# Graph network with two attention walks: the sixteen additions of a step set apart in VectorE's order

## Chip, cores, metric

The kernel runs on one core of one Trainium2 chip. The metric is the time of one execution on the device in microseconds (us), as the median of several runs. Engines go by short names: PE (TensorE, matmuls), PEld (its weight loads), DVE (VectorE), ACT (ScalarE), POOL (GpSimd) and SP (SyncE, which only issues transfers).

## What is computed

Four graph layers run over 6250 nodes of 128 features and 100,000 edges that arrive sorted by target. The second layer is attention with eight heads, the fourth attention with two. Both follow one pattern, cut here from the reference:

```
w    = einsum('ehd,ehd->eh', q[e_dst], k[e_src])      # one score per edge and head
mx   = segment_max(w, e_dst)                          # per target node
ex   = exp(w - mx[e_dst])
den  = segment_sum(ex, e_dst)
agg  = segment_sum(ex * v[e_src], e_dst)              # then divided by den[e_dst]
```

The first layer is a graph convolution, the third a relational convolution with eight edge types; between the layers stand layer norms, batch norms and dense products. The change touches the two attention layers alone.

## The kernel before

Edges are handled in 832 tiles of 128 (T = 832), and one routine, `attention_edges`, walks over them for both attention layers: the **first walk** carries the tile names `l1te_...` and its accumulator is `l1acc_acc` (144 columns per window of 128 nodes), the **second walk** carries `l3te_...` and accumulates into `l_acc` (130 columns per window). A walk makes NS = 52 steps of S = 16 tiles, in four groups of G = 4 tiles. Every engine has its own loop over the steps, written out by hand, and semaphores join them. An engine takes its instructions in the written order, so an instruction that waits holds up everything behind it on that engine.

The walk is a pipeline over steps. In the loop's step s, DVE works on scores of step s, on maxima of step b = s - 1, on weights and sums of step z = s - 2, and finishes the sums of step y = s - 3:

- `gather` (POOL, L1554): one indirect transfer per tile brings 128 rows of keys and values into a ring of 48 tiles (R = 48). From tile 48 on, POOL waits before each group of four for the `weigh` of the group that used those places twelve groups earlier.
- `look_up` (PE, L1599): four matmuls that fetch the queries of one group into one of two banks. It waits for the `product` two groups earlier.
- `product` and `reduce` (DVE, L1801, L1810): query times key, summed per head, one group at a time.
- `scan_forward`, `scan_back`, `spread_ends`, `scan_carries`, `pick`, `pick_sum`, `join_ends`, `take_top`, `shift` (DVE, L1818 to L1884): the running maximum per target of a whole step, with PE in between (`turn_scores` L1607, `summarise` L1613, `hand_back` L1620). After `shift`, ACT takes the exponentials (L1718 to L1726), PE turns them (`spread_alpha` L1640, `turn_weights` L1628) and ACT copies them (L1734). SP issues the next mask and index transfers once `shift` is done.
- `make_sel` (DVE, L1791): the 0/1 matrix from edges to places in a window, one group at a time. `make_selt` (L1785) makes the transposed one for a whole step; ACT widens it for `look_up`.
- `weigh` (DVE, L1912): weights times values, one group at a time.
- `sum_up` (PE, L1651): one matmul per tile sums the weighted values by target into a slot of a PSUM bank. A bank holds three tiles (TB3 = 3); the first walk has three such banks, the second two.
- `add` (DVE, L1928): adds one tile's slot to the window's place in the accumulator. It waits until PE has summed the tile's whole bank (all three tiles), and for the addition before it, since two tiles may hit one window:

```
dve.wait_ge(summed, min(T, t // TB3 * TB3 + TB3))
...
if t >= 1:
    dve.wait_ge(added, t)
```

- `make_factor` and `scale_lead` (DVE, L1892, L1902): rescale the first window of a step when its maximum grows; `scale_lead` waits for all additions of the step before.

The order on PE within one step, as far as it matters here: `turn_scores(b)`, `look_up(4s+2)`, `summarise(b)`, sums 12 to 15 of step y, `look_up(4s+3)`, `hand_back(b)`, sums 0 to 3 of step z, `look_up(4s+4)`, sums 4 to 7, `look_up(4s+5)`, sums 8 and 9, `spread_alpha(b)`, `turn_weights(b)`, sums 10 and 11. Since 16 leaves a remainder of 1 when divided by 3, the place at which a bank begins moves on by one tile from step to step, and the pattern of waits repeats every three steps.

In the second walk, `Outputs` adds five small DVE instructions per step (L1457 to L1481) and its own matmuls; these finish the fourth layer's output for one window at a time.

On DVE before the change, additions 8 to 11 of step y stand together after `make_sel(4z)`, 12 to 15 after `make_sel(4z+1)`, 0 and 1 of step z after `make_sel(4z+2)`, 2 and 3 after `join_ends`, and 4 to 7 at the step's end after `make_sel(4z+3)`.

Of the kernel before, what the change touches and what calls it, by code (L numbers as in the profile page):

```python
# [20 lines left out]
S = 16  # L21
# [1463 lines left out]
def attention_edges(nc, g, sem, name, heads, queries, first, acc, aw, outputs=None):  # L1485
# [13 lines left out]
    with Stage(nc, name) as st:  # L1499
# [47 lines left out]
        with nc.Block() as block:  # L1547
# [230 lines left out]
            def _(dve):  # L1778
                windows = {}

                def make_selt(s):
                    dve.wait_ge(local_in[s % 2], 16 * (s // 2 + 1))
                    if s >= 2:
                        dve.wait_ge(widened, s - 1)
                    nc.vector.tensor_scalar(selt[:, s % 2, :, :].rearrange("p s e -> p (s e)"), local[:, s % 2, :],  # L1785
                                            g.tile_f[:, 0:1], None, ALU.is_equal).then_inc(selt_made, 1)

                def make_sel(n):
                    if n >= V:
                        dve.wait_ge(summed, G * (n - V + 1))  # L1790
                    nc.vector.tensor_tensor(sel[:, n % V, :, :], g.iota[:, :].unsqueeze(1).broadcast_to([P, G, P]),  # L1791
                                            g.dloc[:, n * G:(n + 1) * G].unsqueeze(2).broadcast_to([P, G, P]),
                                            ALU.is_equal).then_inc(sel_made, 1)

                def product(n):
                    r = n % RG * G
                    dve.wait_ge(gathered[n % RG], 16 * (G * (n // RG) + min(G, MOST - n * G)))
                    dve.wait_ge(looked, n + 1)
                    if n >= 2:
                        dve.wait_ge(reduced, n - 1)  # L1800
                    nc.vector.tensor_tensor(prod[:, n % 2, :, :], pq[n % 2][:, :].rearrange("p (s f) -> p s f", f=D),  # L1801
                                            rows[:, r:r + G, D:], ALU.mult).then_inc(used, 1)

                def reduce(n):
                    s, j = n // GS, n % GS
                    dve.wait_ge(used, n + 1)
                    if s >= 2:
                        dve.wait_ge(scores_turned, s - 1)
                    to = scores[:, s % 2, j * G * HS:(j + 1) * G * HS].rearrange("p (s h) -> p s h", h=HS)[:, :, 0:heads]
                    nc.vector.tensor_reduce(to, prod[:, n % 2, :, :].rearrange("p s (h d) -> p s h d", h=heads),  # L1810
                                            X, ALU.add).then_inc(reduced, 1)
# [9 lines left out]
                def scan_back(b):  # L1821
                    nc.vector.tensor_tensor_scan(both[:, 2 * P - 1:P - 1:-1], mask[:, b % 2, 1, ::-1], pb[:, P - 1::-1], FAR,
                                                 ALU.add, ALU.max).then_inc(scanned, 1)
# [63 lines left out]
                def make_factor(b):  # L1887
                    dve.wait_ge(alpha_spread, b + 1)
                    dve.wait_ge(taken, b + 1)
                    if b >= 1:  # L1890
                        dve.wait_ge(scaled, 2 * b)
                    nc.vector.tensor_scalar(factor[:, :], pw[b % 2][:, 2 * P:2 * P + 2 * HS], g.lead[:, b:b + 1], g.rest[:, b:b + 1],  # L1892
                                            ALU.mult, ALU.add).then_inc(factored, 1)
# [13 lines left out]
                def weigh(n):  # L1907
                    k, r = n % GS * G, n % RG * G
                    dve.wait_ge(taken, n // GS + 1)
                    if n >= V:  # L1910
                        dve.wait_ge(summed, G * (n - V + 1))
                    nc.vector.tensor_tensor(ve[:, n % V, :, 0:D].rearrange("p s (h d) -> p s h d", h=heads),  # L1912
                                            rows[:, r:r + G, 0:D].rearrange("p s (h d) -> p s h d", h=heads),
                                            px[n // GS % 2][:, 0, k:k + G, 0:heads].unsqueeze(3).broadcast_to([P, G, heads, HD]),
                                            ALU.mult).then_inc(weighted, 1)

                def add(t):
                    if t not in windows:
                        ws = windows_of(nc, g, mybir.EngineType.DVE, t)
                        windows.update({t + i: ws[i] for i in range(G)})  # L1920
                    w = windows.pop(t)
                    dve.wait_ge(summed, min(T, t // TB3 * TB3 + TB3))
                    if t % S == 0:
                        dve.wait_ge(scaled, 2 * (t // S) + 2)
                    if t >= 1:
                        dve.wait_ge(added, t)
                    part = acc[:, bass.ds(w * aw, aw)]
                    nc.vector.tensor_tensor(part, part, slot(t), ALU.add).then_inc(added, 1)  # L1928
# [9 lines left out]
                for s in range(NS + 3):  # L1938
                    b, z, y, k = s - 1, s - 2, s - 3, s - LAG
                    has_a, has_b, has_z, has_y, has_k = s < NS, 0 <= b < NS, 0 <= z < NS, y >= 0, late and k >= 0  # L1940
                    if has_a:
                        product(GS * s)
                    if has_k:
                        dve.wait_ge(added, S * y + 8)
                        o.cap(dve, k)
                    if has_y:
                        weigh(GS * y + 3)
                    if has_b:
                        scan_forward(b)
                        scan_back(b)  # L1950
                    if has_a:
                        reduce(GS * s)
                    if has_b:
                        spread_ends(b)
                    if has_k:
                        o.invert(dve, k)
                    if has_z:
                        make_factor(z)
                        make_sel(GS * z)
                    if has_y:  # L1960
                        for i in range(8, 12):
                            add(S * y + i)
                    if has_a:
                        product(GS * s + 1)
                    if has_z:
                        weigh(GS * z)
                    if s + 1 < NS:
                        make_selt(s + 1)
                    if has_b:
                        scan_carries(b)  # L1970
                    if has_k and k >= 1:
                        o.take_apart(dve, k - 1)
                    if has_a:
                        reduce(GS * s + 1)
                    if has_z:
                        make_sel(GS * z + 1)
                    if has_y:
                        for i in range(12, 16):
                            add(S * y + i)
                    if has_z:  # L1980
                        scale_lead(z)
                    if has_a:
                        product(GS * s + 2)
                    if has_z:
                        weigh(GS * z + 1)
                    if has_b:
                        pick(b)
                    if has_k and k >= 1:
                        o.weigh(dve, k - 1)
                    if has_a:  # L1990
                        reduce(GS * s + 2)
                    if has_b:
                        pick_sum(b)
                    if has_z:
                        make_sel(GS * z + 2)
                        add(S * z)
                        add(S * z + 1)
                    if has_b:
                        join_ends(b)
                    if has_z:  # L2000
                        add(S * z + 2)
                        add(S * z + 3)
                    if has_a:
                        product(GS * s + 3)
                    if has_b:
                        take_top(b)
                    if has_z:
                        weigh(GS * z + 2)
                    if has_b:
                        shift(b)  # L2010
                    if has_k and k >= 1:
                        o.finish(dve, k - 1)
                    if has_a:
                        reduce(GS * s + 3)
                    if has_z:
                        make_sel(GS * z + 3)
                        for i in range(4, 8):
                            add(S * z + i)
                if late:
                    dve.wait_ge(added, T)  # L2020
                    for k in range(NS + 2 - LAG, o.EACH):
# [840 lines left out]
```

## Time and profile before

| | us |
|---|---|
| median of 3 runs | 7499.52 |
| lowest and highest of them | 7488.31, 7521.16 |
| the profiled execution, its own time | 7490.05 |
| its span, first to last instruction | 7488.0 |

The profile is of one execution. The two walks lie at about 1630 to 3112 us and 6000 to 7490 us of its span, some 40% of it. Of the 832 additions of a walk each takes 0.28 to 0.31 us of DVE; nearly all of a walk's other DVE work comes in instructions over a group of four tiles.

In a timeline, a row gives the start, the duration, and in brackets how long the engine had been idle before it and who ended that. DVE's instructions overlap at their edges, so what an instruction costs its engine is the distance to the start of the next one, not its duration. The names of some releasers are stale, because semaphores are used again by later stages: a DMA named in a wait of a walk can stand for a semaphore that PE updates there. The ends of PE's rows are modelled.

### The profile page before, as it was taken

How to read it: one execution, taken by the hardware profiler on the slowest of the kernel's cores; microseconds unless marked ns; L12 is line 12 of the kernel's file. 1: busy time of each engine (PE TensorE's matmuls, PEld its weight loads, DVE VectorE, ACT ScalarE, POOL GpSimd, SP SyncE). 2: the span in 40 equal slices, each digit the busy share in tenths (PEclk: the TensorE clock that was granted, in tenths of full speed). 3: DMA queues.
4: the chain of work that ended last, by engine and by line, in shares of the span. 5: the costliest groups of instructions: out<-in, count | busy, mean ns of one | idle time of the engine just before them, and what ended most of it. 6: DMA issues, size and time to landing. Idle time of an engine off the chain costs nothing. (4 is left out here: it accounts for less than half of the span.)

```text
span 7488.0 us, 90163 instructions
## 1 busy us (share of the span) xinstructions
PE 4489.4 (60%) x19028; PEld 3623.6 (48%) x19028; DVE 4066.4 (54%) x11899; ACT 1218.7 (16%) x3505; POOL 4088.6 (55%) x4195
## 2 busy tenths in 40 slices
PE   4576777655655565687666666434344446666666
PEld 4565666545545554443444444333333345565555
DVE  7344444446666666754555555344444446666666
ACT  4122222211111111152011111000000111111111
POOL 1555555545555555203666666566666555565553
PEclk9666666666666666698888888655555556666666
DMA  2433333333333333335444444322222333333333
GB/s 47 124 88 89 93 89 90 90 89 95 102 97 99 102 101 98 91 132 221 130 126 131 132 128 129 66 55 57 57 58 58 52 106 104 108 112 110 108 111 66
DMA packets 451977, 737.64 MB, mean 99 GB/s; under 512 B 103370, under 2 KB 309283, under 8 KB 444996
## 3 DMA queue, kind: packets, MB, share of 16 engines
q0 software_dynamic: 173296, 436.67, 22.4%
q1 hardware_dynamic: 269684, 289.63, 11.8%
q10 hardware_dynamic: 8592, 6.82, 0.3%
q8 instruction: 146, 2.39, 0.1%
q14 instruction: 259, 2.12, 0.1%
HBM read 613.74 MB, written 120.20 MB: 98 GB/s over the span
## 5 line engine op out<-in xcount | busy, mean ns | idle before, releaser
L1554 POOL DMA_INDIRECT xh<-pair_d,src_i x1658 | 1644.3, 992 | 1283.3 <-issue 443.5
L2380 POOL DMA_INDIRECT l2e_rows<-msg_d,msg_i x829 | 803.3, 969 | 647.0 <-issue 209.9
L964 POOL DMA_INDIRECT l0e_rows<-node_d,src_i x832 | 790.8, 950 | 581.0 <-PE l0e_ps L1120 334.9
L1119 PE MATMUL l0e_ps<-l0e_rows,l0e_sel 128*128 128x256 f32 x1664 | 811.5, 585 | 423.7 <-issue 196.6
L819 POOL DMA_INDIRECT l2f_rows<-msg_d,msg_i x829 | 785.6, 948 | 440.6 <-issue 232.3
L853 PE MATMUL l2f_ps<-l2f_rows,l2f_sel 128*128 128x128 f32 x1664 | 417.0, 419 | 602.1 <-DVE xh L884 484.5
L2493 PE MATMUL l2e_ps<-l2e_rows,l2e_sel 128*128 128x256 f32 x1664 | 504.9, 437 | 403.0 <-DVE l2e_sel L2585 388.0
L853 PEld LDWEIGHTS l2f_ps<-l2f_rows,l2f_sel 128*128 128x128 f32 x1664 | 370.2, 312 | 678.2 <-DVE xh L884 365.5
L1184 DVE TENSOR_TENSOR early_acc<-early_acc,l0e_ps 128x264 f32 x832 | 356.7, 429 | 560.8 <-issue 253.2
L2552 DVE TENSOR_TENSOR l_acc<-l_acc,l2e_ps 128x256 f32 x832 | 349.6, 420 | 532.1 <-DMA l0e_rows<-node_d,src_i 351.6
L884 DVE TENSOR_TENSOR xh<-xh,l2f_ps 128x128 f32 x832 | 238.4, 287 | 687.0 <-DMA l2e_rows<-msg_d,msg_i 418.9
L1599 PE MATMUL l1te_pq<-l1t_queries,l1te_wide 128*128 x1664 | 363.2, 387 | 412.5 <-DVE l1te_prod L1801 361.4
L1119 PEld LDWEIGHTS l0e_ps<-l0e_rows,l0e_sel 128*128 128x128 f32 x1664 | 377.0, 277 | 453.9 <-issue 387.6
L2493 PEld LDWEIGHTS l2e_ps<-l2e_rows,l2e_sel 128*128 128x128 f32 x1664 | 338.1, 218 | 519.5 <-DVE l2e_sel L2585 418.9
L1599 PEld LDWEIGHTS l1te_pq<-l1t_queries,l1te_wide 128*128 128x128 f32 x1664 | 313.0, 281 | 468.0 <-issue 467.9
L1120 PEld LDWEIGHTS l0e_ps<-l0e_of_rel,l0e_sel 128*128 128x128 f32 x1664 | 462.0, 278 | 107.6
L1599 PE MATMUL l3te_pq<-l3t_queries,l3te_wide 128*128 x1664 | 371.3, 395 | 237.4 <-DVE l3te_prod L1801 155.6
L1651 PE MATMUL l3te_ps<-l3te_ve,l3te_sel 128*128 128x130 f32 x1664 | 425.6, 404 | 110.7 <-DVE l_acc L1928 64.4
L1599 PEld LDWEIGHTS l3te_pq<-l3t_queries,l3te_wide 128*128 128x128 f32 x1664 | 328.4, 293 | 276.5 <-issue 276.1
L1651 PEld LDWEIGHTS l3te_ps<-l3te_ve,l3te_sel 128*128 128x128 f32 x1664 | 352.4, 294 | 166.7 <-DVE l_acc L1928 86.6
L1928 DVE TENSOR_TENSOR l1acc_acc<-l1acc_acc,l1te_ps 128x144 f32 x832 | 250.7, 301 | 313.0 <-DMA l0e_rows<-node_d,src_i 168.3
L1651 PE MATMUL l1te_ps<-l1te_ve,l1te_sel 128*128 128x144 f32 x1664 | 412.6, 412 | 10.3 <-DVE l1te_ve L1912 10.3
(435 smaller groups left out, 7961.0 us busy)
## 6 DMA issues: line engine op xcount, KB each, us to landing
l0e_rows<-in_edge_attr_dram SPq DMA_DIRECT2D x832, 64.0 KB
msg_d<-l2a_msg SPq DMA_DIRECT2D x50, 1024.0 KB
l1te_local<-local_d SPq DMA_DIRECT2D x52, 512.0 KB
l2e_local<-local_d SPq DMA_DIRECT2D x52, 512.0 KB
l3te_local<-local_d SPq DMA_DIRECT2D x52, 512.0 KB
xh<-pair_d,src_i POOLq DMA_INDIRECT x1658
msg_d<-l2e_msg SPq DMA_DIRECT2D x50, 512.0 KB
l0e_rows<-node_d,src_i POOLq DMA_INDIRECT x832
```

Of the source, the lines that this page charges most:

```text
L819: pool.indirect_dma_start(rows[:, t % R, :], None, table, bass.IndirectOffsetOnAxis(index[:, t:t + 1], 0)) \
L853: nc.tensor.matmul(ps[t % B][:, 0:D], sel[:, n % V, t % G, :], rows[:, t % R, :], start=True, stop=True).then_inc(summed, 1)
L964: pool.indirect_dma_start(rows[:, t % R, 0:D], None, table, bass.IndirectOffsetOnAxis(g.src_i[:, t:t + 1], 0)).then_inc(gathered[t % R], 16)
L1119: nc.tensor.matmul(ps[r % B][:, 0:2 * D], sel[:, r // G % 2, r % G, :], rows[:, r, :], start=True, stop=True)
L1120: nc.tensor.matmul(ps[r % B][:, 2 * D:W0], sel[:, r // G % 2, r % G, :], of_rel[:, r // G % 2, r % G, :], start=True, stop=True).then_inc( ...
L1184: nc.vector.tensor_tensor(one, one, ps[s][:, 0:W0], ALU.add).then_inc(added, 1)
L1554: pool.indirect_dma_start(rows[:, t % R, :], None, g.pair_d, bass.IndirectOffsetOnAxis(g.src_i[:, t:t + 1], 0)).then_inc(gathered[n % RG], 16)
L1599: mm = nc.tensor.matmul(pq[n % 2][:, i * D:(i + 1) * D], wide[:, n // GS % 2, n % GS * G + i, :], queries[:, bass.ds(ws[i] * D, D)], start ...
L1651: nc.tensor.matmul(slot(t), sel[:, n % V, t % G, :], ve[:, n % V, t % G, :], start=True, stop=True).then_inc(summed, 1)
L2380: pool.indirect_dma_start(rows[:, t % R, :], None, table, bass.IndirectOffsetOnAxis(index[:, t:t + 1], 0)).then_inc(gathered[t % R], 16)
L2493: nc.tensor.matmul(ps[t % B][:, 0:width], sel[:, t // G % 2, t % G, :], rows[:, t % R, :], start=True, stop=True).then_inc(summed, 1)
L2552: nc.vector.tensor_tensor(part, part, ps[t % B][:, 0:width], ALU.add).then_inc(added, 1)
```

## The change

Only the order on DVE changes, in the loop that both walks share. No instruction is added or removed, and each keeps its waits. Every one of the sixteen additions of a step now has an instruction of another kind before and behind it. Additions 8 and 9 of step y move ahead, to both sides of `reduce(4s)`; 10 goes behind `make_factor`, 11 stays behind `make_sel(4z)`; 12 moves ahead to behind `weigh(4z)`, 13 behind `make_selt`, 14 behind `scan_carries`, 15 behind `reduce(4s+1)`, with `make_sel(4z+1)` between it and `scale_lead`. Of step z, addition 0 moves ahead of `reduce(4s+2)`, 1 behind it, 2 and 3 around `join_ends`, 4 behind `product(4s+3)`, 5 and 6 around `weigh(4z+2)`, 7 behind `shift` and ahead of `reduce(4s+3)`.

```diff
--- before.py
+++ after.py
@@ -1948,36 +1948,46 @@
                     if has_b:
                         scan_forward(b)
                         scan_back(b)
+                    if has_y:
+                        add(S * y + 8)
                     if has_a:
                         reduce(GS * s)
+                    if has_y:
+                        add(S * y + 9)
                     if has_b:
                         spread_ends(b)
                     if has_k:
                         o.invert(dve, k)
                     if has_z:
                         make_factor(z)
+                    if has_y:
+                        add(S * y + 10)
+                    if has_z:
                         make_sel(GS * z)
                     if has_y:
-                        for i in range(8, 12):
-                            add(S * y + i)
+                        add(S * y + 11)
                     if has_a:
                         product(GS * s + 1)
                     if has_z:
                         weigh(GS * z)
+                    if has_y:
+                        add(S * y + 12)
                     if s + 1 < NS:
                         make_selt(s + 1)
+                    if has_y:
+                        add(S * y + 13)
                     if has_b:
                         scan_carries(b)
                     if has_k and k >= 1:
                         o.take_apart(dve, k - 1)
+                    if has_y:
+                        add(S * y + 14)
                     if has_a:
                         reduce(GS * s + 1)
+                    if has_y:
+                        add(S * y + 15)
                     if has_z:
                         make_sel(GS * z + 1)
-                    if has_y:
-                        for i in range(12, 16):
-                            add(S * y + i)
-                    if has_z:
                         scale_lead(z)
                     if has_a:
                         product(GS * s + 2)
@@ -1987,35 +1997,41 @@
                         pick(b)
                     if has_k and k >= 1:
                         o.weigh(dve, k - 1)
+                    if has_z:
+                        add(S * z)
                     if has_a:
                         reduce(GS * s + 2)
+                    if has_z:
+                        add(S * z + 1)
                     if has_b:
                         pick_sum(b)
                     if has_z:
                         make_sel(GS * z + 2)
-                        add(S * z)
-                        add(S * z + 1)
+                        add(S * z + 2)
                     if has_b:
                         join_ends(b)
                     if has_z:
-                        add(S * z + 2)
                         add(S * z + 3)
                     if has_a:
                         product(GS * s + 3)
+                    if has_z:
+                        add(S * z + 4)
                     if has_b:
                         take_top(b)
                     if has_z:
+                        add(S * z + 5)
                         weigh(GS * z + 2)
+                        add(S * z + 6)
                     if has_b:
                         shift(b)
                     if has_k and k >= 1:
                         o.finish(dve, k - 1)
+                    if has_z:
+                        add(S * z + 7)
                     if has_a:
                         reduce(GS * s + 3)
                     if has_z:
                         make_sel(GS * z + 3)
-                        for i in range(4, 8):
-                            add(S * z + i)
                 if late:
                     dve.wait_ge(added, T)
                     for k in range(NS + 2 - LAG, o.EACH):
```

## Rows read from the trace of the kernel before

**Rows 1.** Windows, 24 steps per walk: busy PE, PEld, DVE, ACT, POOL; clock, DMA, GB/s.
```profile
1925.80:2591.80 666.00, 389.28 (x1800) 341.78 (x1800) 428.01 (x1177) 85.50 (x217) 376.90 (x384) 0.64 0.34 100
6455.30:7104.10 648.80, 436.62 (x1992) 375.78 (x1992) 433.46 (x1272) 109.43 (x337) 384.65 (x384) 0.65 0.38 110
```
**Rows 2.** DVE's waits, first walk, same 24 steps: total us, times, longest.
```profile
DVE l1acc_acc L1928 <- DMA l0e_rows<-node_d,src_i: 92.2, 22, 5.6
DVE l1te_both L1818 <- DMA tb_raw<-edges_d,starti: 72.7, 9, 8.2
...
DVE l1acc_acc L1902 <- DVE l1acc_acc L1928: 5.8, 20, 0.3
```
**Rows 3.** DVE's waits, second walk, its 24 steps.
```profile
DVE l3te_both L1818 <- DMA l0e_rows<-node_d,src_i: 65.2, 8, 8.3
DVE l_acc L1928 <- remote: 63.9, 17, 4.3
...
DVE l3te_both L1818 <- PE l3te_pb L1607: 12.4, 6, 2.8
```
**Rows 4.** DVE's timeline, end of one step of the first walk.
```profile
2303.93 0.67 DVE L1810 TENSOR_REDUCE l1te_scores<-l1te_prod 128x32 f32<-128x512 f32 x1
2304.53 0.67 DVE L1791 TENSOR_TENSOR l1te_sel<-iota,dloc 128x512 f32<-128x512 f32 x1
...
2306.14 0.30 DVE L1928 TENSOR_TENSOR l1acc_acc<-l1acc_acc,l1te_ps 128x144 f32 x1 [0.21 <-DVE l1acc_acc L1928]
2306.65 0.30 DVE L1928 TENSOR_TENSOR l1acc_acc<-l1acc_acc,l1te_ps 128x144 f32 x1 [0.21 <-issue]
2306.87 0.68 DVE L1801 TENSOR_TENSOR l1te_prod<-l1te_pq,xh 128x512 f32<-128x512 f32 x1
```
**Rows 5.** DVE's timeline, additions of the second walk.
```profile
6725.58 0.29 DVE L1928 TENSOR_TENSOR l_acc<-l_acc,l3te_ps 128x130 f32 x1 [0.21 <-DVE l_acc L1928]
6725.79 0.68 DVE L1801 TENSOR_TENSOR l3te_prod<-l3te_pq,xh 128x512 f32<-128x512 f32 x1
```
**Rows 6.** PE's timeline, first walk: one look_up, one summarise, four sums.
```profile
2302.97 2.07 PE L1599 MATMUL l1te_pq<-l1t_queries,l1te_wide 128*128 x8 [4.32 <-DVE l1te_prod L1801]
...
2309.52 0.22 PE L1613 MATMUL l1te_pb<-l1te_spread,by_head 128*8 128x32 f32 x2 [0.57 <-issue]
...
2318.81 2.29 PE L1651 MATMUL l1te_ps<-l1te_ve,l1te_sel 128*128 128x144 f32 x8
```
**Rows 7.** DVE's timeline, first walk: long waits and the work around them.
```profile
2258.79 0.42 DVE L1818 TENSOR_TENSOR_SCAN l1te_both<-l1te_mask,l1te_pb 128x128 f32<-128x128 bf16 x1 [7.99 <-DMA tb_raw<-edges_d,starti]
...
2282.50 0.30 DVE L1928 TENSOR_TENSOR l1acc_acc<-l1acc_acc,l1te_ps 128x144 f32 x1 [4.52 <-DMA l0e_rows<-node_d,src_i]
...
2301.78 0.30 DVE L1928 TENSOR_TENSOR l1acc_acc<-l1acc_acc,l1te_ps 128x144 f32 x1 [3.92 <-DMA l0e_rows<-node_d,src_i]
...
2302.80 0.68 DVE L1912 TENSOR_TENSOR l1te_ve<-xh,l1te_pw 128x512 f32<-128x512 f32 x1
...
2309.29 0.18 DVE L1829 TENSOR_TENSOR l1te_spread<-by_tile,l1te_both 128x32 f32<-128x32 f32 x1
...
2313.15 0.97 DVE L1785 TENSOR_SCALAR l1te_selt<-l1te_local,tile_f 128x2048 bf16<-128x2048 bf16 x1
2317.49 0.23 DVE L1838 TENSOR_TENSOR_SCAN l1te_over<-l1te_ends,l1te_over,l1te_pb 8x16 f32<-8x16 f32 x1 [3.37 <-DMA node_d<-l1t_queries]
...
2317.73 0.65 DVE L1810 TENSOR_REDUCE l1te_scores<-l1te_prod 128x32 f32<-128x512 f32 x1
...
2321.22 0.30 DVE L1928 TENSOR_TENSOR l1acc_acc<-l1acc_acc,l1te_ps 128x144 f32 x1 [2.25 <-PE l1te_ps L1651]
```
**Rows 8.** POOL's timeline, first walk: first and last of twelve gathers, and the next.
```profile
2284.27 0.95 POOL L1554 DMA_INDIRECT xh<-pair_d,src_i  x1 [4.02 <-DVE l1te_ve L1912]
...
2299.03 0.95 POOL L1554 DMA_INDIRECT xh<-pair_d,src_i  x1 [0.30 <-issue]
2303.75 1.07 POOL L1554 DMA_INDIRECT xh<-pair_d,src_i  x1 [3.77 <-DVE l1te_ve L1912]
```

## The prediction

> **What bounds the kernel now.** I read the windows first, then DVE's waits, then the timelines of DVE, PE and POOL around the additions, because the change touches two stages only and its worth is set there.
>
> Over 24 steady steps the first walk takes 666.0 us, 27.75 a step, and the second 648.8, 27.03 a step [rows 1]. No engine is full: DVE is busy 17.8 and 18.1 us of a step, POOL 15.7 and 16.0, PE's matmuls 16.2 and 18.2. So a step is a chain of waits, not one engine's work. DVE carries the order: all of a step's joins run through it.
>
> DVE's idle time has two kinds. The short kind stands between two additions in a row: 0.21 us each [rows 4, 5]. In a step eleven additions follow directly on another one (three in each four, one in each pair), and `scale_lead` follows on addition 15, with 0.29 us of idle time (5.8 us over 20) [rows 2]. The long kind is 2 to 8 us. In the first walk 22 long waits of additions take 92.2 us and nine of the forward scan 72.7 us over 24 steps, 6.9 us a step [rows 2]. In the second it is 65.2, 63.9 and 12.4 us, 5.9 a step [rows 3]. The long ones repeat every three steps, at four places in the first walk [rows 7]: the scan at a step's start (7.99 us), addition 7 at a step's end (4.52), addition 3 behind `join_ends` (3.92), and `scan_carries` with addition 12 behind it (3.37 and 2.25). I call them A, C, B and D.
>
> POOL shows what goes along with them. It issues twelve gathers in a run, from 2284.27 to 2299.03, 1.34 us apart, then stands until the next `weigh`, and issues again at 2303.75 [rows 8]. Long wait B ends at 2301.78, between the two [rows 7]: 2.75 us after the run's last gather was issued, and before the `weigh` that lets POOL go on.
>
> **The change part by part.**
>
> *The short gaps.* An addition with an addition behind it costs DVE 0.51 us from start to start (2306.14 to 2306.65); with a `product` behind it 0.22 (2306.65 to 2306.87) [rows 4], in the second walk 0.21 [rows 5]. Setting one apart saves 0.29: 0.21 of idle time and 0.08 of overlap at the edge. Eleven give 3.19 us a step. `scale_lead` now has `make_sel` ahead of it and saves 0.29 + 0.08 = 0.37. Two separators are too short to cover the 0.51 in full. The two carry scans take 0.24 (2317.49 to 2317.73) [rows 7], so with 0.22 for the addition 0.05 us stays open. `take_top`, of the size of an addition, takes about 0.20, which leaves 0.09. So 3.19 + 0.37 - 0.14 = 3.42 us a step, over 2 x 52 steps **356 us**.
>
> The Trainium skill speaks against this (VectorE: DVE Perf Modes, "The DRAIN you can't avoid"): after every op the pipe must empty before the next, and by its measurement a semaphore behind each op costs nothing extra. By that rule the 0.29 would be paid wherever the addition stands, and the 356 us would be nothing. The row differs: a `product` starts 0.22 us into an addition of 0.30, and only another addition waits it out.
>
> *New short waits.* An addition waits for its bank's third tile, and those that move ahead meet sums that PE has just begun. PE's four sums take 2.29 us, 0.57 each, and `summarise` 0.22, starting 0.23 us behind `spread_ends` (2309.29 to 2309.52) [rows 6, 7]. In one step of three, addition 10 needs sum 12: ready about 0.23 + 0.22 + 0.57 = 1.0 us after `spread_ends` starts, asked for at 0.3. That is 0.7 us of waiting. In another of the three, addition 11 needs sum 13 at 1.6, and is reached at 1.1: 0.5. In the third, addition 6, now right behind `weigh(4z+2)`, needs sum 8, which PE makes after a `look_up` of 2.07 us that starts 0.97 us behind `product(4s+3)` (2302.00, just behind addition 3): ready near 2305.4, asked for near 2303.8, so 1.6. Together 2.8 us in three steps, over both walks **97 us**. The lower bound is nothing, if PE runs ahead; the upper is twice this, if the long kind lands there too.
>
> *Work that used to stand ahead of a long wait.* These waits are PE's, not DVE's: in the first walk PE's rows end well before DVE is let go. What DVE did before such a wait was hidden by it. At C, addition 7 now comes ahead of `reduce(4s+3)` and `make_sel(4z+3)`, 0.60 us each [rows 4]: 1.2 us in three steps that no longer lie in front. That is 42 us over both walks. At D, addition 12 now stands ahead of `make_selt` (0.9), the carry scans (0.24), a `reduce` and a `make_sel`: 2.3 us in three steps, in the first walk only, 40 us [rows 7]. Together **82 us**. If the sums are there by then, it is nothing.
>
> *Gaps in front of A.* The three gaps of additions 4 to 7 lie between `shift` and the scan. The scan of A waits for what `shift` starts on ACT and PE, so 0.87 us in three steps only lengthen that wait: **30 us**.
>
> Number and size of instructions, transfers and matmuls stay as they are. Moved additions issue no DMA; SP's mask transfers hang on `shift`, which stands behind additions 4, 5 and 6 now (0.66 us later) and behind fewer gaps.
>
> So far 356 - 97 - 82 - 30 = 147 us. This takes the long waits as fixed in length. The other end is that their ends are fixed in time by the gathers, and then DVE's speed between them buys nothing. Two rows speak for that end: POOL's runs of twelve with the long wait's end behind each [rows 8], and the second walk, where DVE does 96 instructions and 5.5 us more in 24 steps and a step is yet 0.7 us shorter [rows 1]. Against it: a short gap that lies on the way to the next `weigh` delays the gathers too, and three of them do so behind A. Between 147 and 0 I take half, 74 us: 7490 - 74 = 7416 for the profiled execution. The median of the runs shown is 0.13% above that execution's time, so **7425 us** as a median, 1.0% less than before.
>
> **The rivals.**
>
> *Most of it arrives.* The long waits keep their length and DVE's former cover is not missed: 356 - 97 = 259 us, 7240 as a median. For it speaks that DVE joins everything; against it, that a step's time does not follow DVE's load.
>
> *The long waits take it all.* Each saved gap becomes waiting for the same event: 7500, within 0.5%. For it speak POOL's runs.
>
> *Slower: the gathers start later.* If the long waits end with POOL's runs, only the way from a long wait's end to the next `weigh` counts. Behind B it now holds additions 4 and 5 (+0.44 us). Behind C it holds `reduce` and `make_sel` (+1.2), behind D the 2.3 us less four saved gaps (+1.1, first walk only). Behind A three gaps fall away and addition 11 waits (-0.4). In three steps that is +2.3 us in the first walk and +1.2 in the second, 62 us in all: 7560. It decides as soon as the runs of twelve stay and nothing in them gets shorter.
>
> *The gap belongs to the addition, not to its neighbour.* This is what the skill's rule, named above, would make of it. Then nothing of the 356 us is saved, 97 + 82 us come on top, and the time is about 7680. The rows speak against it, as every addition ahead of another kind of instruction shows 0.21 or 0.22.
>
> **How the numbers follow.** Forecast, a gain between 0.5 and 2.2%: 0.32. Most of it arrives, over 2.2%: 0.18. All taken: 0.22. Gathers later: 0.26. Gap stays: 0.02. The runs before spread by 0.4%, so 0.5% is about what can be told from no change. Faster 0.32 + 0.18 = 0.50, same 0.22, slower 0.26 + 0.02 = 0.28. The forecast's own range is 7335 to 7460. The range of 8 in 10 reaches to the case where most arrives (7235) and a little past the later gathers (7580).
>
> **What would show it.** The additions' short gaps of 0.21 us should all but vanish in DVE's waits, and `scale_lead`'s 0.29 with them. The long waits should stay in kind, four in three steps in the first walk, and be longer in sum. Additions 6, 10 and 11 should show waits of 0.5 to 1.6 us on PE's sums. If POOL still issues in twelves and the steps are as long, the gathers set the pace. If steps shrink by over 2 us with the long waits unchanged, DVE did. I am wrong if the long waits, whose cause the trace does not show, dissolve or multiply in the new order.

## The result and the profile after

The changed kernel takes 7565.14 us (median of 10 runs, 7546.02 to 7574.57) against 7500.17 before (10 runs): ratio 1.0078, interval 1.0062 to 1.0094, so 0.8% slower where 1.0% faster was forecast. The profiled execution has a span of 7574.7 us, 87 more than before; the medians lie 65 apart, since the execution profiled before was a short one of its runs and the one after a long one. From first to last instruction the first walk went from 1483.7 to 1476.0 us, the second from 1493.7 to 1576.0: the loss is in the second.

The windows of the same 24 steps as in [rows 1], after (us, then busy PE, PEld, DVE, ACT, POOL, clock, DMA share, GB/s):

```profile
1932.46:2593.81 661.35, 399.99 (x1800) 353.13 (x1800) 410.03 (x1176) 86.77 (x217) 381.58 (x384) 0.64 0.35 101
6474.52:7173.07 698.55, 404.25 (x1992) 357.70 (x1992) 414.49 (x1272) 111.29 (x337) 382.94 (x384) 0.68 0.35 102
```

DVE is busy for 18 to 19 us less, as the additions now overlap their neighbours, yet a step went from 27.75 to 27.56 us in the first walk and from 27.03 to 29.11 in the second. DVE's waits in these windows (total us, times, longest), first walk, then second:

```profile
DVE l1acc_acc L1928 <- DMA l0e_rows<-node_d,src_i: 150.5, 36, 8.4
DVE l1acc_acc L1928 <- PE l1te_ps L1651: 63.2, 42, 2.4
DVE l1te_both L1818 <- DMA tb_raw<-edges_d,starti: 25.4, 7, 4.7
...
DVE l_acc L1928 <- remote: 136.7, 22, 8.2
DVE l3te_both L1818 <- DMA l0e_rows<-node_d,src_i: 74.8, 9, 9.1
DVE l_acc L1928 <- PE l3te_ps L1651: 44.0, 42, 4.0
```

Every wait of an addition or of `scale_lead` on the addition before it is gone. In their place the additions' long waits rose from 92.2 to 150.5 us [rows 2] and from 63.9 to 136.7 [rows 3]. (The nine waits of the scan in [rows 2] include one that lies just ahead of its window.) Worked out from DVE's timeline over 41 steps, the mean wait in us per three steps at each place:

| place | first walk, before, after | second, before, after |
|---|---|---|
| scan_forward (A) | 8.2, 3.9 | 10.2, 10.2 |
| additions 10 and 11 | short gaps, 3.3 | short gaps, 1.5 |
| scan_carries, addition 12 (D) | 5.5, 8.0 | 0.3, 6.9 |
| additions 14 and 15 | 1.9, 4.4 | 2.1, 3.4 |
| addition 0 | 0, 1.8 | 0, 4.6 |
| addition 3 (B) | 4.2, 3.1 | 4.3, 0.9 |
| addition 6 | short gaps, 1.7 | short gaps, 1.5 |
| addition 7 (C) | 4.5, 4.3 | 4.6, 6.5 |
| length of three steps | 83.3, 82.7 | 81.1, 87.7 |

The new wait at addition 12 in the second walk, on DVE:

```profile
6702.71 0.68 DVE L1912 TENSOR_TENSOR l3te_ve<-xh,l3te_pw 128x512 f32<-128x512 f32 x1
6710.92 0.29 DVE L1928 TENSOR_TENSOR l_acc<-l_acc,l3te_ps 128x130 f32 x1 [7.54 <-remote]
6711.12 0.75 DVE L1785 TENSOR_SCALAR l3te_selt<-l3te_local,tile_f 128x2048 bf16<-128x2048 bf16 x1
...
6716.48 0.68 DVE L1912 TENSOR_TENSOR l3te_ve<-xh,l3te_pw 128x512 f32<-128x512 f32 x1
```

PE beside it: `look_up(4s+2)`, the sums of step y, `look_up(4s+3)`, then nothing until `hand_back`:

```profile
6697.68 1.15 PE L1599 MATMUL l3te_pq<-l3t_queries,l3te_wide 128*128 x8
...
6701.19 2.07 PE L1651 MATMUL l3te_ps<-l3te_ve,l3te_sel 128*128 128x130 f32 x8
6703.05 1.82 PE L1599 MATMUL l3te_pq<-l3t_queries,l3te_wide 128*128 x8
6712.35 0.61 PE L1620 MATMUL l3te_pb<-l3te_over,of_head 8*128 8x16 f32 x2 [7.48 <-DVE l3te_back L1840]
```

And POOL, the first and last of twelve gathers and the next:

```profile
6693.40 0.95 POOL L1554 DMA_INDIRECT xh<-pair_d,src_i  x1 [4.41 <-DVE l3te_ve L1912]
...
6707.41 0.95 POOL L1554 DMA_INDIRECT xh<-pair_d,src_i  x1 [0.30 <-issue]
6717.43 0.95 POOL L1554 DMA_INDIRECT xh<-pair_d,src_i  x1 [9.07 <-DVE l3te_ve L1912]
```

By the records PE has finished the sums by 6703.3. DVE is let go at 6710.92, 3.5 us after POOL issued its last gather, and POOL goes on only after the next `weigh`, 5.56 us later, so it stood for 10.0 us; the stop in [rows 8], at place B, took 4.7. In the trace's semaphore events (the moments at which a count goes up) the four sums are counted at 6710.70 to 6710.83, all but at once, and `look_up(4s+2)`, whose record ends at 6698.84, at 6710.62. Before, 91 of 103 waits of over 2.5 us in 42 steps of each walk end 2.5 to 3.8 us after POOL's last gather; after, 65 of 114 do, and 44 end within 1.4 us of a gather, most of them while POOL's run is still going or just at its end: addition 7 and the forward scan in the first walk, addition 0 in the second.

### The profile page after: what moved, and what is told of

Read it like the earlier page. It is cut to its first block and busy times, and to the rows that moved or that the text cites. A ratio compares the mean times of both kernels' runs of the same rounds, so it can differ in the third digit from the quotient of the medians.

```text
span 7574.7 us, 90163 instructions
## 1 busy us (share of the span) xinstructions
PE 4402.2 (58%) x19028; PEld 3568.9 (47%) x19028; DVE 3990.2 (53%) x11899; ACT 1222.5 (16%) x3505; POOL 4097.6 (54%) x4195
## 5 line engine op out<-in xcount | busy, mean ns | idle before, releaser
L1928 DVE TENSOR_TENSOR l_acc<-l_acc,l3te_ps 128x130 f32 x832 | 234.4, 282 | 421.8 <-remote 282.0
L1599 PE MATMUL l3te_pq<-l3t_queries,l3te_wide 128*128 x1664 | 352.7, 379 | 175.8 <-DVE l3te_prod L1801 120.5
L1651 PE MATMUL l3te_ps<-l3te_ve,l3te_sel 128*128 128x130 f32 x1664 | 375.0, 384 | 87.2 <-issue 59.9
L1599 PEld LDWEIGHTS l3te_pq<-l3t_queries,l3te_wide 128*128 128x128 f32 x1664 | 310.5, 279 | 218.3 <-issue 216.3
```

The costliest lines, as they stand in the source:

```text
L1599: mm = nc.tensor.matmul(pq[n % 2][:, i * D:(i + 1) * D], wide[:, n // GS % 2, n % GS * G + i, :], queries[:, bass.ds(ws[i] * D, D)], start ...
L1651: nc.tensor.matmul(slot(t), sel[:, n % V, t % G, :], ve[:, n % V, t % G, :], start=True, stop=True).then_inc(summed, 1)
```

## Experiments

Theory G: while POOL issues gathers, PE's completions reach DVE late. DVE then stands until POOL has used up what the `weigh`s have let it issue. (The 44 waits just named do not fit this second sentence; what ends them is not known.) Its rivals stand in each expectation. Each ratio is to the kernel before on the same chip.

**Gathers left out (e3, e4).** Of 829 gathers per walk the first 48 remain, in the order of before and in the new one:

```
-                for t in range(MOST):          # POOL; its wait on weighted goes too
+                for t in range(R):
-                    dve.wait_ge(gathered[n % RG], ...)      # in product
+                    if n < RG:
+                        dve.wait_ge(gathered[n % RG], 16 * G)
```

> The order of before; both walks leave out every gather past the first 48 tiles (later tiles work on rows gathered for earlier ones, so the output is another). Theory G: the long waits of 2 to 8 us vanish in both walks, a step falls from 27.5 us to 21 to 23 us, the time to 6850 to 7050 us. Rival (the long waits are PE's own work and order, and gathers only run alongside): the long waits stay at 2 to 8 us, a step stays above 26 us, 7350 to 7500.

> The new order; both walks leave out every gather past the first 48 tiles, as in e3. Theory G: with no gathers the saved gaps count: 200 to 350 us below e3_nog_before, so 6550 to 6850. Rival (the loss lies in the order of additions against PE's sums, gathers or not): as slow as e3_nog_before or slower.

e3: 6842.73 us, ratio 0.9087 (0.9049 to 0.9124). e4: 6647.26 us, 0.8817 (0.8781 to 0.8853). Windows of the same 24 steps, e3:

```profile
1869.36:2361.17 491.81, 354.13 (x1802) 307.86 (x1802) 422.37 (x1178) 85.67 (x216) 0.00 (x0) 0.73 0.10 33
6018.43:6519.91 501.48, 378.32 (x1994) 326.14 (x1993) 432.42 (x1273) 108.72 (x337) 0.00 (x0) 0.76 0.13 42
```

and e4:

```profile
1872.57:2322.96 450.39, 332.34 (x1802) 288.87 (x1802) 405.93 (x1177) 85.50 (x216) 0.00 (x0) 0.80 0.11 36
5924.90:6373.56 448.66, 339.83 (x1995) 297.69 (x1994) 411.00 (x1273) 111.18 (x338) 0.00 (x0) 0.83 0.15 47
```

The long waits need the gathers: without them no wait in e3's windows is longer than 0.8 us, and a step takes 20.5 and 20.9 us. In e3 the additions and `scale_lead` wait 288 times in each window, twelve times a step, as many as there are short gaps. The change is then worth 195 us, 1.73 and 2.20 us a step. What is left are the additions' waits for sums, e4, first and second walk:

```profile
DVE l1acc_acc L1927 <- PE l1te_ps L1649: 42.1, 48, 2.2
...
DVE l_acc L1927 <- PE l3te_ps L1649: 36.6, 45, 2.2
```

**Parts of the change (e1, e2, e5).** e1 sets apart only additions 8 to 15, e2 only 0 to 7. e5 is the new order but for:

```
+                        for i in range(12, 16):     # behind make_sel(4z+1)
+                            add(S * y + i)
```

> Only additions 8 to 15 stand apart; 0 to 7 stay in pairs and in a four as before. Theory G (while POOL issues gathers, PE's completions reach DVE late; the time is POOL's 20 us of gathers per step plus its stops, and addition 12, now asked for right behind weigh(4z), gives POOL a fifth stop in three steps of the second walk): this half carries the loss, 7540 to 7600 us, with the 7 us wait of addition 12 in both walks. Theory C (the loss is cover: reduce and make_sel that no longer lie ahead of additions 4 to 7): this half alone gains its six gaps and scale_lead, about 150 us, so 7350 to 7450.

> Only additions 0 to 7 stand apart; 8 to 15 stay in fours. Theory G with addition 12 as the culprit: no new long wait, the waits of additions 0, 3 and 7 move little, so 7400 to 7490. Theory C (cover lost at additions 4 to 7): the loss is here, 7530 to 7600.

> The new order with additions 12 to 15 back in a four behind make_sel, in front of scale_lead; 8 to 11 and 0 to 7 stay apart. Theory D (addition 12, put right behind weigh(4z) and ahead of make_selt and scan_carries, is what costs: DVE stands 7 us there while POOL works off its credit): the wait at addition 12 falls back to 0 to 5 us and the time to 7400 to 7490. Rival (additions 8 to 11, which now delay the scans' followers and meet unfinished sums, carry the loss of the half): 7530 to 7600.

e1: 7616.05 us, 1.0119 (1.0077 to 1.0162). e2: 7486.68 us, 0.9935 (0.9916 to 0.9954). e5: 7481.26 us, 1.0008 (0.9993 to 1.0022). So 0 to 7 alone gain 0.65%; setting 8 to 11 apart as well costs 0.7%, and 12 to 15 another 0.7%. Theory D holds half of the loss only. In e5's second walk the wait it was to remove stands at `scan_carries` and addition 12 again, 4.7 us per three steps (0.3 before); that DVE waits there because it reaches the place sooner, with the gaps ahead of it gone, is a reading that no run tests. In e1 the wait at addition 12 is 8.8 us per three steps in the first walk but 3.4 in the second, and addition 0 of the second walk, which e1 leaves where it was, waits 4.0; in e2, which moves it, it waits 0.0.

**One wait more on POOL (e6, e9, e8, e7).** The order of DVE stays; POOL stops at the place where DVE will want PE's results:

```
                         pool.wait_ge(weighted, n - RG + 1)
+                        if n % GS == 3:                       # e6, e7, e8
+                            pool.wait_ge(scores_turned, n // GS)
+                        if n % GS == 0 and n > RG:            # e8, e9
+                            pool.wait_ge(summed, S * (n // GS - 3))
```

> The order of before, and one wait more on POOL: the gathers of group 4s+3, which weigh(4y+3) ahead of the forward scan lets go, also wait for the turned scores for which that scan waits. Theory G (PE's completions reach DVE only when POOL has stopped issuing): the scan's 8 us wait (A, one step in three) falls to 2 to 4.5 us, and the time by 50 to 150 us, to 7350 to 7450. Rival (POOL's runs only go along with the wait): the wait stays at 8 us, and a wait more on POOL can only delay the gathers, 7500 to 7600.

> The new order with one wait more on POOL alone: the gathers of group 4s+4, which weigh(4z) ahead of addition 12 lets go, wait for the sums of step y, among them those that addition 12 needs. The scan's wait is left as it is. Theory G: addition 12's wait falls from 7 to 8 us to 1 to 3 us in both walks, and the time from 7565 to 7400 to 7500, no slower than the kernel before. Rival (the wait is made by PE's queue in front of sum 14, POOL or not): the wait stays above 6 us, 7540 to 7650.

> The new order with that wait on POOL, and a second one: the gathers of group 4s+4, which weigh(4z) ahead of addition 12 lets go, also wait for the sums of step y. Theory G: addition 12's wait falls from 7 us to 2 to 4, the scan's from 9 to 2 to 4.5, and the time to 7300 to 7450, below the kernel before. Rival: nothing falls, 7565 to 7700.

> The order of e2_z_only with the same wait more on POOL as in e6. Theory G: both gains add up, 7300 to 7420. Rival: as e2 or slower, 7487 to 7580.

e6: 7366.63 us, 0.9861 (0.9842 to 0.9880). e9: 7450.16 us, 0.9979 (0.9961 to 0.9996). e8: 7371.41 us, 0.9861 (0.9842 to 0.9881). e7: 7340.66 us, 0.9826 (0.9808 to 0.9844), the fastest that does all the work. The waits of the forward scan in e6, first and second walk, against 72.7 us in [rows 2] and 65.2 + 12.4 us in [rows 3]:

```profile
DVE l1te_both L1820 <- DMA tb_raw<-edges_d,starti: 21.0, 9, 2.6
...
DVE l3te_both L1820 <- PE l3te_pb L1609: 25.7, 15, 1.9
DVE l3te_both L1820 <- DMA l0e_rows<-node_d,src_i: 12.2, 5, 2.5
```

A wait added to POOL alone took the scan's longest wait from 8 us to 2.6 and the kernel 1.4% below before. The gain is not the same in both walks: the 24 steps take 627 and 638 us (666 and 649 before, on a chip 0.4% slower), and in the second walk the additions' long waits rose from 63.9 us [rows 3] to 91.0. e9 does the same for addition 12: 8.0 and 6.9 us per three steps became 1.8 and 1.6, three steps of the second walk went from 87.7 us to 82.8, about as much as that wait fell, and the loss of the change is gone. In e8, with both, addition 12 waits 1.7 and 1.1 us and the scan 3.4 and 4.4, but additions 14 and 15 wait 5.9 and 9.1, and the time is that of e6.

**More stops (e10, e11).** As e7, with one and two waits more (`n % GS == 2` for sum 9, `n % GS == 1` for sum 5):

> e7_pool_waits_z with a second wait on POOL: the gathers of group 4s+6, which weigh(4z+2) lets go, wait for sum 9, the last that addition 7 can need. Theory G: addition 7's wait (4.2 us one step in three of the first walk) falls to 1.5 to 3, the time by 0 to 80 us, to 7260 to 7340. Rival: POOL has no slack left for a second stop in each step, 7340 to 7420.

> As e10, and a third wait: the gathers of group 4s+5, which weigh(4z+1) lets go, wait for sum 5, the last that addition 3 can need. If every stop ends the nearest wait early, 7200 to 7320; if each stop of POOL costs about 3 us and three in a step use up its 6 to 7 us of slack, 7350 to 7500.

e10: 7541.73 us, 1.0096 (1.0078 to 1.0114). e11: 7562.74 us, 1.0107 (1.0071 to 1.0143). Both are slower than either side expected. In e10's first walk addition 7's wait did fall, from 4.2 us per three steps in e7 to 0.9, but new ones came up behind it: 6.5 at addition 14, 4.4 at `pick`, 2.7 at addition 0. In e11 the scan waits 8.3 and 12.1 us per three steps again, though POOL still stops for its scores, and `scan_carries` in the first walk 10.3; why is not known. POOL issues for 20 us (16 times 1.25) in a step of 26 (e7), so there was little to give; that this is the reason was not tested by itself.

**Issuing or bytes (e12).** The order of before, rows half as long:

```
-    pool.indirect_dma_start(rows[:, t % R, :], None, g.pair_d, ...)
+    pool.indirect_dma_start(rows[:, t % R, 0:D], None, g.pair_d.rearrange("n (u d) -> (n u) d", d=D), ...)
```

> The order of before; every gather of both walks fetches rows half as long (0.5 KB instead of 1 KB, from a table read as twice as many rows), so the values of a row are stale and the output is another; POOL issues as many gathers. If POOL's issuing holds PE's completions back, the gathers still take 1.25 us each and the long waits stay: 7400 to 7520. If the moved bytes do it, the waits shrink towards those of e3_nog_before: 6900 to 7250.

7326.12 us on a chip where the kernel before takes 7356.08: ratio 0.9959 (0.9937 to 0.9982). Traffic fell from 100 and 110 GB/s [rows 1] to 65 and 73, POOL's busy time did not:

```profile
1889.20:2530.43 641.23, 389.60 (x1800) 341.34 (x1800) 426.68 (x1177) 85.60 (x214) 376.44 (x384) 0.65 0.22 65
6339.46:6976.34 636.88, 437.21 (x1992) 377.16 (x1992) 432.83 (x1272) 109.22 (x338) 383.24 (x384) 0.66 0.24 73
```

Its long waits, first walk against 72.7 and 92.2 us [rows 2], second against 65.2 and 63.9 [rows 3]:

```profile
DVE l1te_both L1818 <- DMA tb_raw<-edges_d,starti: 82.8, 12, 8.3
DVE l1acc_acc L1928 <- DMA l0e_rows<-node_d,src_i: 55.2, 15, 4.9
...
DVE l3te_both L1818 <- DMA l0e_rows<-node_d,src_i: 63.9, 8, 8.1
DVE l_acc L1928 <- remote: 56.7, 15, 4.1
```

Against the kernel before on its own chip, half the bytes gain 0.4%, no gathers 9%: the long waits go in the main with the gathers issued, not with their bytes. In the first walk the additions' long waits are shorter, the scan's longer; the rows before are of another chip, so what of this the bytes do cannot be told.

## Why the prediction was wrong

- *Short gaps, 3.42 us a step:* right. In e4 against e3 a step is 1.73 and 2.20 us shorter while e4's additions wait 1.75 and 1.53 us for sums, together 3.5 and 3.7. An addition ahead of another kind of instruction now takes 0.20 us from start to start (6710.92 to 6711.12 above), against 0.51 ahead of an addition [rows 4]. As the prediction read the Trainium skill (VectorE: DVE Perf Modes, "The DRAIN you can't avoid"), nothing would be saved; the same section adds that "A next op that is not held starts earlier", and the 0.20 us agree with that.
- *New short waits, 97 us:* too small. e4, without the gathers, shows 78.7 us in 2 x 24 steps, 170 us over the walks. Additions 10 and 6 wait about as predicted in the changed kernel (1.1 and 1.7 us per three steps of the first walk, 0.7 and 1.6 predicted); 14 and 15 were not foreseen.
- *Work that stood ahead of a long wait, 82 us:* **this step failed.** It took the long waits to stay where they were, and costed D "in the first walk only". At D the first walk lost 2.5 us in three steps (2.3 predicted). The second was costed at nothing, since the trace before shows no wait there; it got 6.6, over 52 steps 114 us, more than the 82 us by which the whole walk grew. C cost 1.9 us more in the second walk and nothing in the first, against 1.2 in both; addition 0 of the second walk got a wait, 4.6 us, that no step had, while addition 3's shrank by 3.4.
- *Gaps in front of A, 30 us:* not borne out. They were to lengthen A by 0.87 us in three steps; the second walk's scan changed by no more than 0.1 us in sum, and in the first A fell by 4.3.
- *Half taken:* this mean between two ends, long waits fixed in length or in time, left out that they can multiply, so neither end held. That was named as what would make the forecast wrong.
- *The rival of later gathers* gave 7560, close to what came. Its ground, that the long waits hang on POOL's gathers, is what e3, e4, e6 and e9 show; that the way from a stop of POOL to the next `weigh` sets the rest was not tested by itself. That its total fits is luck: it put +2.3 us per three steps on the first walk and +1.2 on the second, and -0.6 and +6.6 came.

Why DVE met no wait at D in the second walk of the old order, and which of its places gets one in a new order, was not computed from the rows; e1, e2 and e5 show that it moves with every part of the order. Shown is that the change gains without the gathers (e3, e4) and that one stop of POOL takes away the new wait and with it the loss (e9).

## What to carry to other kernels

Before gaps on one engine are closed, look at what ends that engine's long waits; where they end at a fixed distance behind another engine's run of transfers, as 91 of 103 did here, the saved time can come back as waiting. Leaving that stream out in a trial run (e3, e4) tells in one step whether the gaps are worth anything. A wait added to the engine that runs ahead, at the one place where its stream is in the way (e6), gained 1.4%, more than any reordering here; a second such place in each step (e10) lost it again.

## What was not expected of the hardware

With the gathers running, matmuls that by their records ended long ago are counted by the semaphores late, by 11.8 us in the wait shown above (6698.84 to 6710.62), several within 0.13 us. In the kernel before PE's completions come at 0.5 to 0.7 per us within 1 us of a gather's issue, and at 5 to 7 per us from 2.5 to 3 us behind it, by the trace's semaphore events, of which some are missing. DVE's own completions are not late in the same way: while POOL issues from 2303.75 on [rows 8], an addition waits 0.21 us for the one before it [rows 4]. Whether PE works late or only reports late, and what in the issuing does it, stays open; halving the bytes took 0.4% off the time. The mean granted clock was 0.64 and 0.65 in the walks before and 0.73 and 0.76 without gathers (e3). The scan's wait needs no faster clock to fall: in e6's first walk it fell at 0.60.
